# Turning each group of chunks one run of pieces ahead of its gates, in an adjacency kernel on one core

## What was changed

In the window, the turns of a group are put one run of pieces ahead of its gates: those of the first group stand right behind the mix's last product and ahead of the turn of y, those of each later group right behind the gates of the group before. Twelve pieces stand ahead of the first gates, where ten did and two of them ahead of the turn of y; the numbers of pieces behind the groups change so that there are still 32. VectorE takes the sums of the first group ahead of the second phase's norm, and then each group's products ahead of the next group's sums.

```diff
-LEAD = 10
+LEAD = 12
...
-BEHIND = (3, 2, 2, 2, 2, 2, 2, 1, 2, 1, 1, 2)
+BEHIND = (3, 2, 2, 2, 2, 2, 1, 1, 1, 1, 1, 2)
...
     groups = chunk_groups(FIRST, 0, chunks)
-    plan = [("piece", 0), ("piece", 1), ("turn", 0)] + [("piece", k) for k in range(2, n)]
-    for group, behind in zip(groups, BEHIND):
-        plan += [("chunk", c) for c in group] + [("gate", c) for c in group]
+    plan = [("chunk", c) for c in groups[0]] + [("turn", 0)] + [("piece", k) for k in range(n)]
+    for group, later, behind in zip(groups, groups[1:] + [[]], BEHIND):
+        plan += [("gate", c) for c in group] + [("chunk", c) for c in later]
         for _ in range(behind):
             plan.append(("piece", n))
             n += 1
...
             def build(b, par):
-                for group in chunk_groups(FIRST, 0, chunks) if b else chunk_groups(0, 1, chunks):
-                    for c in group:
-                        add(b, par, c)
+                if b == 0:
+                    for group in chunk_groups(0, 1, chunks):
+                        for c in group:
+                            add(b, par, c)
+                        for c in group:
+                            multiply(b, par, c)
+                    return
+                groups = chunk_groups(FIRST, 0, chunks)
+                for group, later in zip(groups, groups[1:] + [[]]):
                     for c in group:
                         multiply(b, par, c)
+                    for c in later:
+                        add(b, par, c)
...
                     elif step[0] == "norm":
+                        if step[1] == PHASES - 1 and b < B - 1:
+                            for c in chunk_groups(FIRST, 0, chunks)[0]:
+                                add(b + 1, 1 - par, c)
                         norm0(b, par, step[1])
```

## The computation

```python
def _L0_gnn_ref(x, W, U, w_scale):            # W = adj, (8, 2048, 2048); x is (8, 2048, 64)
    Ws = 0.5 * (W + jnp.swapaxes(W, -1, -2))
    A = jax.nn.sigmoid(U @ U.T)
    K = Ws * A[None, :, :]
    deg = jnp.maximum(K.sum(axis=-1), EPS)
    d = jax.lax.rsqrt(deg)
    K = K * d[:, :, None] * d[:, None, :]
    return w_scale * jnp.einsum('bnm,bmc->bnc', K, x)
...
def _L1_gnn_ref(input, adj, weight, bias):
    support = jnp.einsum('bnf,fo->bno', input, weight)
    out = jnp.einsum('bmn,bmo->bno', adj, support)
    return out + bias
x = _layernorm(x + _L0_gnn_ref(x, adj, L0_gnn_U, L0_gnn_w_scale), axis=-1)
x = _layernorm(x + _L1_gnn_ref(x, adj, L1_gnn_weight, L1_gnn_bias), axis=-1)
```

## Baseline

| | |
|---|---|
| time, median of 3 | 871.54 us (871.18 to 872.22) |
| profiled execution, its own time | 868.17 us |
| its span | 866.4 us |
| PE busy | 828.6 us, 96% |
| DVE busy | 573.2 us, 66% |
| ACT busy | 314.6 us, 36% |
| POOL busy | 259.4 us, 30% |
| idle of PE until DMA landed rows, 60 to 800 us | 4.0 us in 7 waits |
| idle of PE until DVE scaled xs, 60 to 800 us | 0.9 us in 5 waits |
| granted TensorE clock | 0.998 |

### One profiled run, no edit

The page is one execution under the profiler, slowest core; times in us unless marked ns, Lnnn a source line. Parts: engine busy times, 40 slices in busy tenths (PEclk is TensorE's granted clock), DMA queues, the critical chain, the costliest instruction groups (busy, mean ns, idle before and its releaser), DMA issues.

```text
span 866.4 us, 13545 instructions
## 1 busy us (share of the span) xinstructions
PE 828.6 (96%) x4864; PEld 421.4 (49%) x4864; DVE 573.2 (66%) x1557; ACT 314.6 (36%) x663; POOL 259.4 (30%) x166
## 2 busy tenths in 40 slices
PE   4779999999999999999999999999999999999996
PEld 3445445554455544555345544555445554455533
DVE  4981479655796368962788547965589636896146
ACT  4454323432343414444235332343234341444300
POOL 1660037300581006800176003730058100680000
PEclk9999999999999999999999999999999999999999
DMA  8990998659967598577976589865987759850761
GB/s 335 421 345 1 328 356 292 236 168 367 340 220 290 176 373 302 171 291 250 390 269 204 224 313 367 289 220 179 363 336 240 291 184 371 297 170 1 264 246 25
DMA packets 79842, 227.57 MB, mean 263 GB/s; under 512 B 38688, under 2 KB 38816, under 8 KB 63392
## 3 DMA queue, kind: packets, MB, share of 16 engines
q1 hardware_dynamic: 79328, 226.65, 71.7%
q10 hardware_dynamic: 448, 0.07, 0.0%
HBM read 222.50 MB, written 4.19 MB: 262 GB/s over the span
## 4 chain that ended last, share of the span: by engine, by line
PE 80%; DMA 10%; DVE 6%; issue 2%; SPq 1%; POOL 1%; ACT 0%; POOLq 0%; DVEq 0%
PE ps_a L512 21%; PE ps_o L565 21%; DMA rows<-in_adj 10%; PE ps_t L494 9%; PE ps_t L436 7%; PE ps_c L494 4%; PE ps_c L436 4%; PE ps_a L454 3%; PE ps_o L636 2%; PE ps_v L454 2%; PE ps_o L576 2%; DVE rows L791 1%; PE ps_c L463 1%; PE ps_v L551 1%; PE ps_o L436 1%
## 5 line engine op out<-in xcount | busy, mean ns | idle before, releaser
L411 POOL TENSOR_TENSOR shared<-shared,rows 128x1024 f32<-128x1024 f32 (+7 forms) x160 | 258.7, 1617 | 517.4 <-ACT shared L725 444.7
L565 PE MATMUL ps_o<-rows,xs 128*64 128x512 f32 x896 | 213.9, 603 | 1.3 <-DVE xs L858 0.9
L679 ACT ACTIVATE ps_a<-ps_a 128x512 f32<-128x512 f32 (+3 forms) x195 | 93.8, 519 | 255.1 <-PE ps_a L454 255.1
L512 PE MATMUL ps_a<-rows,shared 128*64 128x512 f32 x640 | 176.4, 600 | 0.0
L783 DVE TENSOR_TENSOR rows<-rows,ps_t 128x512 f32<-128x512 f32 (+3 forms) x195 | 111.8, 608 | 25.8 <-PE ps_t L436 25.8
L791 DVE SCALAR_TENSOR_TENSOR rows<-rows,ps_a 128x512 f32<-128x512 f32 (+3 forms) x195 | 112.0, 606 | 1.8 <-ACT ps_a L679 0.5
L436 PEld LDWEIGHTS ps_t<-ident,rows 128*128 128x128 f32 x669 | 73.4, 143 | 80.9 <-issue 55.7
L565 PEld LDWEIGHTS ps_o<-rows,xs 128*64 128x64 f32 x896 | 56.2, 136 | 110.3 <-issue 110.3
L436 PE MATMUL ps_t<-ident,rows 128*128 128x128 f32 x669 | 98.8, 286 | 7.2 <-DMA rows<-in_adj 2.8
L512 PEld LDWEIGHTS ps_a<-rows,shared 128*64 128x64 f32 x640 | 50.1, 136 | 92.0 <-issue 85.3
L703 ACT COPY shared<-ps_t 128x512 f32<-128x512 f32 x64 | 34.5, 595 | 146.8 <-PE ps_t L494 146.8
(11 more groups left out here) (118 smaller groups left out, 799.1 us busy)
## 6 DMA issues: line engine op xcount, KB each, us to landing
rows<-in_adj SPq DMA_DIRECT2D x128, 1024.0 KB, 6.9
rows<-in_adj SPq DMA_DIRECT2D x128, 512.0 KB, 8.1
rows<-in_adj SPq DMA_DIRECT2D x64, 256.0 KB, 9.0
xs<-in_x SPq DMA_DIRECT2D x8, 512.0 KB, 6.9
out<-xs SPq DMA_DIRECT2D x7, 512.0 KB, 3.8
out<-xs SPq DMA_DIRECT2D x2, 128.0 KB, 2.1
out<-xs SPq DMA_DIRECT2D x4, 64.0 KB, 1.7
rows<-in_L_gnn_U SPq DMA_DIRECT2D x1, 128.0 KB, 2.1
```

What stands on the lines that cost most here:

```text
L411: pool.tensor_tensor(acc, acc, rows[:, place(j, par), lo * P:hi * P], ALU.add).then_inc(acc_step, 1)
L512: product = pe.matmul(ps_a[C * half:C * half + C, phase, :], z[:, i], moving, start=first, stop=True, skip_group_check=True)
L565: last = pe.matmul(ps_o[C * q:C * q + C, h, :], xs[:, par, m, :], rows[:, place(m, par), g * CW:(g + 1) * CW], start=(m == spread_order[0] ...
L679: act.activation(banked(gate_banks, b, c), banked(gate_banks, b, c), ACT.Sigmoid).then_inc(gate_done, 1)
```

## Expected

TensorE was taken to bound the kernel; 0.9 us a window won at the front, mostly lost waiting for VectorE in the last groups and at the column sums, left 0.1 us, about 1 us over seven windows: 870.6 us (868.0 to 873.3).

## On the chip

The edit cost 0.97% of the run time.

The changed kernel takes 879.45 us (median of 4 runs, 876.52 to 881.76) beside 871.8 us for the kernel before (4 runs): ratio 1.0097, 95% interval 1.0062 to 1.0132. It is slower, by about 8 us. Its profiled execution took 876.52 us with a span of 874.7 us (before: 868.17 and 866.4), so the two traces hold the loss: 8.3 us between the spans. Both are traces of executions quicker than the medians, by 2.9 and 3.6 us.

What follows compares the result with a forecast made beforehand.

Steps and rivals of the forecast that it cites:

- TensorE bounds the kernel, and the change can only remove or make waits: Whole kernel: TensorE is busy for 96% of the span, waiting 5.3 us between 60 and 800 us; no matmul is removed.
- The first sums fit under the turn of y and do not delay the norm: Window front: VectorE's first sums should fit under the turn of y and delay the norm by nothing.
- The front gains 0.9 us a window: Window front: 0.15 us norm wait covered, 0.5 from row 8's load, 0.3 from a later row; together about 0.9 us.
- VectorE is full at the end, so the gain of the front becomes a wait: Last groups: VectorE has no idle and ends at 368.6 us against 368.2, so the front's gain turns into a wait.
- TensorE uses up its slack of 0.6 us at the column sums: Column sums at window end: TensorE leaves them, its about 0.6 us of slack used up, some 0.1 us earlier a window.
- The sum: All seven windows: some 0.1 us earlier a window gives about 1 us, so 870.6 us.
- The slower case that I named: Front gains only 0.5 us, VectorE ends 0.8 late, longer one-piece stall: 0.4 us a window, 874.3 us; slower by over 0.2%: 0.16.

## Review

### Why the prediction was wrong

The prediction was 870.6 us, 1 us faster; measured were 879.45 us, a ratio of 1.0097 (1.0062 to 1.0132). The main cause: the change takes two pieces from behind the last six groups of chunks, where VectorE works without a pause (18.36 us busy of 18.36), and puts them ahead of the first gates. TensorE therefore has 1.75 us less work to do while VectorE does the same, and waits: the stretch from group 6's third gate to the first column sum shrinks from 18.50 to 17.97 us instead of to 16.75. That is 1.22 us in each of seven windows, 8.5 us. The front of the window was to pay for it and won only 0.1 us a window, because two loads of adj that its turns need land no sooner than before.

Three kernels show the part of the tail. With VectorE's products of the last five groups halved (half of each of those chunks stays without its gate) the changed kernel went from 879.45 to 875.88 us, while the same cut left the kernel before where it was (ratio 0.9988, 0.9956 to 1.0020). With the new numbers of pieces alone, in the old order, the tail lost the same 1.3 us a window. With nine pieces put back behind the last six groups, the changed kernel's median went to 875.18 us and its median window from 56.5 to 56.0 us, though the intervals of the two times overlap. The part of the front is shown by the kernel with the new numbers in the old order: no turn waited for a load there, and it was only 2.6 us slower than the kernel before, where the new order with the same numbers is about 8 us slower. So the numbers bring the loss in the tail, and the new order forgoes what they would win back at the front.

Point by point:

- **TensorE bounds the kernel, and the change can only remove or make waits.** Right for the kernel before: in the tail TensorE was busy for 18.76 us of 18.76 and VectorE for 18.49. TensorE's busy time is 828.6 us before and 830.3 after.
- **The first sums fit under the turn of y and do not delay the norm.** Right: the second norm's first operation on VectorE begins 2.0 us from the copy of y in every window, where before it began 2.7 to 3.1 us from it, and no wait of TensorE for the norm is left.
- **The front gains 0.9 us a window.** This step failed. Up to group 6 the gain was 0.1 us: two pieces more in 1.66 us instead of 1.75. Half a microsecond of the 0.9 stood on row 8, whose load starts when piece 11 ends and should therefore land sooner. It was issued 1.1 us sooner from ScalarE's copy of y, which marks the end of the mix, and landed at 18.9 us on average in both kernels. In every window group 2's third gate stands a fixed time behind that landing, 0.97 us before and 2.94 to 3.02 us with two pieces more, which cost 1.75 us; so up to there the new order lost 0.2 us, and it won 0.3 us between groups 2 and 6. And I had not looked at row 6. Its turn comes 1.4 us sooner in the new order (12.7 us from the copy of y instead of 14.1), while its load lands when it did, mostly at 13 to 14 us; waits for loads rose from 4.0 to 8.5 us between 60 and 800 us. The issue is not what sets these landings: in that stretch the DMA moved 404 GB/s at a share of 1.03, and row 6 landed 2.5 us behind the load ahead of it in all windows. Issuing row 6 a full 1.3 us sooner left that distance as it was, and the kernel took 880.42 us. With one more piece ahead of the first gates the wait for row 6 nearly went, waits for rows behind it came, and 877.06 us was the time, within the scatter of the changed kernel.
- **VectorE is full at the end, so the gain of the front becomes a wait.** The mechanism was right and the chain was well sized: I had the last product end 19.5 us after group 6's gates begin, and it ended 19.4 us after them (370.84 + 0.68 - 352.08).
- **TensorE uses up its slack of 0.6 us at the column sums.** This step failed as well, and costs some 0.4 us a window: with 0.9 us won at the front and 0.1 us in all, I had let the tail lose 0.8 us, and it lost 1.22. I let VectorE bind only at the end. It binds earlier, in the middle of the one-piece groups: the turns of group 8 and of group 10 wait for sums that stand behind the products of the group before (their steps take 3.50 and 3.47 us instead of 2.96 and 2.95). TensorE loses the time there, and comes to the column sums so late that the old slack is still there: the last product is done 0.83 us before the matmuls behind the column sums begin, and was 0.85 us before.
- **The sum.** With 0.1 us instead of 0.9 at the front and 1.22 us lost in the tail instead of 0.8, a window is 1.13 us longer, 7.9 us in all; I had written 0.1 us shorter. The slower case that I named, 0.4 us a window and 874.3 us, had the right parts, and in both it was too kind: 0.5 us won at the front, 0.9 us lost behind it.

The scatter between runs seems to go with the waits for loads. In four of these kernels ten runs spread over 6 to 11 us, and their traces have turns that wait 1 to 2 us for a row in single windows, at different rows. In the trace of the kernel with the new numbers in the old order no turn waited for a load, and its ten runs lie within 1.7 us (873.07 to 874.79). Why a load lands late in one window and not in another stays open.

### What to carry to other kernels

When two engines feed each other in a window, work that only one of them does is the cover for the other's; moving such cover ahead of the window shortens nothing and leaves the rest of it thinner. Before moving it, add up the busy time of both engines for each stretch, not for the kernel: an engine with a share of 65% on the page was at 100% for 18 us of every batch. And when an order asks for data sooner, look up the landing of each load that it needs, not only of the one that waits today, and what lands just ahead of it: behind a full queue, the two loads that were issued 1.1 and 1.3 us sooner here landed no sooner for it.

### What the runs showed of the hardware

Loads from HBM ran at 404 GB/s over 14 us with DMA share 1.03, on one core. In that stretch a row of 1 MB landed 2.47 to 2.51 us behind the load ahead of it in all 21 windows looked at, whether it was issued 2.1 or 3.4 us from the copy of y. A wait inside a group of matmuls shows only in part as idle time: of the 0.54 us that the turns of group 8 lost, 0.29 was recorded as idle; the steps between equal marks show all of it.
